# Three reorderings in the scan stage of a gated Mamba, MoE and attention block

## The edit

Three instructions or groups of instructions change their place; none is added or removed. On ScalarE, the copy of the turned gate moves from behind the decays of group 5 to behind those of group 7, and the copy of the last C (`c_last`, L618) and the decays of groups 6 and 7 so stand in front of it. On GpSimd, the last subtraction of the angles moves in front of the memsets of `v_ones`. In the queue of loads, the 514 KB of `kvs` (context, weights of keys and values, positions) move behind `mixers` (weights of B and C, 96 KB) and `consts_b` (40 KB).

```diff
             sp.dma_start(ident_f[:, :], consts).then_inc(ld_ident, 16)
-            sp.dma_start(kvs[:, :], kv).then_inc(ld_kv, 16)
             sp.dma_start(mixers[:, :], mixer_w).then_inc(ld_mixer, 16)
             sp.dma_start(consts_b[:, :], consts_bf).then_inc(ld_const, 16)
+            sp.dma_start(kvs[:, :], kv).then_inc(ld_kv, 16)
             sp.dma_start(x_in[:, :], x_own).then_inc(ld_x_wq, 16)
...
+            angles_less(TWO_PI_LO)
             ch.then(pool.memset(v_ones[:, :, :, :], 0.0))
             ch.behind()
             places = v_ones[:, :, :, :].rearrange("p k (a r s) c -> p (k a) r s c", r=2, s=4)
             for r in range(2):
                 at = r * 2 * HD + HD
                 ch.then(pool.memset(places[:, :, r, :, at:at + HD], 1.0), ones_ready)
-            angles_less(TWO_PI_LO)
             ch.then(pool.memset(m_wide[:, :, :], 0.0), m_zero)
...
                 if g == 5:
-                    act.wait_ge(ygate_turned, 1)
-                    ch.then(act.activation(y_gate[:, :], Y_T[:, 0:D], ACT.Copy, scale=-1.0), ygate_copied)
                     act.wait_ge(dbu_by_pool, 6)
                     ch.then(act.activation(c_last, DVE_BANK[:, 0:2 * T].rearrange("p (n l) -> p n l", n=2), ACT.Copy), c_copied)
+            act.wait_ge(ygate_turned, 1)
+            ch.then(act.activation(y_gate[:, :], Y_T[:, 0:D], ACT.Copy, scale=-1.0), ygate_copied)
```

## The program it belongs to

```python
# 1: selective scan over the context, gated by the normed rows (the stage of the change)
u      = silu(conv(in_proj_w @ ctx))
delta  = softplus(dt_proj_w @ (x_proj_w[:8] @ u) + dt_proj_b)
B, C   = x_proj_w[8:24] @ u, x_proj_w[24:] @ u          # 16 states each
state  = state * exp(delta * A) + (delta * u) * B       # step by step in time
y      = (sum over the 16 states of state * C + D * u) * silu(z),  z = layernorm(x)
x      = x + tanh(g_xattn[0]) * y
# 2: mixture of 8 experts (top 2) and a shared one, on layernorm(x)
x      = x + tanh(g_ffn[0]) * moe0(layernorm(x))
# 3: attention, 32 heads of 8, rotary angles; keys and values come from ctx
k, v   = split(ctx @ Wkv);  angles = positions * frequencies; cos and sin turn q and k
x      = x + tanh(g_xattn[1]) * (softmax(q k / sqrt(8)) v @ Wout + bout)
# 4: mixture of 8 experts (top 2)
x      = x + tanh(g_ffn[1]) * moe1(layernorm(x))
```

## Baseline

| what | value |
|---|---|
| median of three runs | 117.92 us (117.73 to 118.31) |
| the profiled execution | 117.76 us, span of its slowest core (core 1) 116.0 us |
| spans of the cores | 112.7 (core 3) to 116.0 us |
| busy shares of core 1 | TensorE 90%, ScalarE 61%, VectorE 59%, GpSimd 39% |
| granted TensorE clock, mean | core 1 0.985, core 3 1.000 |
| granted TensorE clock of core 1, 37.1 to 39.7 us and 39.7 to 42.3 us | 1.00 and 0.79 |
| VectorE's wait for decays at L809 | 3.6 us, once, on core 1 |
| the first matmul of the first experts on core 1 | 45.3 us |

### Profiler output for the unedited kernel

The page is one execution under the profiler, slowest core; times in us unless marked ns, Lnnn a source line. Parts: engine busy times, 40 slices in busy tenths (PEclk is TensorE's granted clock), DMA queues, the critical chain, the costliest instruction groups (busy, mean ns, idle before and its releaser), DMA issues.

```text
span 116.0 us, 2231 instructions; the slowest of 8 cores (112.7 to 116.0 us)
## 1 busy us (share of the span) xinstructions
PE 104.1 (90%) x797; PEld 70.1 (60%) x797; DVE 68.8 (59%) x174; ACT 71.2 (61%) x158; POOL 45.5 (39%) x85
## 2 busy tenths in 40 slices
PE   5799999994996298999999999889899999999990
PEld 2467734563885283666776975455676666557880
DVE  0094499889952835689545214859969745772101
ACT  4438599899918105859965963089999830833210
POOL 8996276999990799000000000646650000000000
PEclk9999999999999968999999999999999999999999
DMA  3979999999999996000324410000000000000001
GB/s 76 175 227 315 287 328 306 325 298 297 304 326 333 315 316 247 33 0 0 116 65 136 153 79 0 0 0 6 0 0 6 0 6 0 3 0 0 0 3 45
DMA packets 5547, 14.86 MB, mean 128 GB/s; under 512 B 720, under 2 KB 2384, under 8 KB 5464
## 3 DMA queue, kind: packets, MB, share of 16 engines
q1 hardware_dynamic: 5536, 14.72, 41.3%
HBM read 14.20 MB, written 0.52 MB: 127 GB/s over the span
## 4 chain that ended last, share of the span: by engine, by line
PE 63%; DVE 14%; ACT 11%; issue 5%; DMA 3%; POOL 1%; DVEq 0%; POOLq 0%
PE bank L1207 16%; PE bank L1229 11%; PE bank L1037 5%; DVE room L809 4%; PE bank L1162 4%; DMA firsts<-in_first 3%; PE bank L1313 3%; PE bank L1218 3%; PE bank L1092 3%; PE bank L1274 2%; ACT bank L585 2%; PE bank L1053 2%; PE bank L1303 2%; ACT room L685 2%; PE bank L1264 2%
## 5 line engine op out<-in xcount | busy, mean ns | idle before, releaser
L1207 PE MATMUL bank<-w_gu,xnt 128*128 128x384 f32 (+4 forms) x80 | 25.4, 462 | 0.0
L1207 PEld LDWEIGHTS bank<-w_gu,xnt 128*128 128x128 f32 x80 | 14.6, 189 | 8.1 <-issue 1.0
L1037 PE MATMUL bank<-warm 128*128 128x512 bf16 x47 | 14.0, 422 | 1.2 <-DVE mean_of L738 1.2
L942 DVE SCALAR_TENSOR_TENSOR experts_room<-experts_room,weight,bank 128x176 f32<-128x176 f32 (+9 forms) x25 | 7.7, 358 | 12.3 <-ACT experts_room L643 12.2
L1162 PE MATMUL bank<-ident_f,room 128*128 128x128 f32 x64 | 9.2, 293 | 5.0 <-POOL room L468 4.9
L1229 PE MATMUL bank<-w_down,experts_room 128*128 128x256 f32 (+1 forms) x56 | 13.6, 381 | 0.0
L1162 PEld LDWEIGHTS bank<-ident_f,room 128*128 128x128 f32 x64 | 8.2, 199 | 5.9 <-POOL room L468 5.8
L809 DVE TENSOR_TENSOR_SCAN room<-bank,room 128x512 f32<-128x512 f32 x8 | 9.4, 1214 | 3.7 <-ACT bank L585 3.6
L643 ACT ACTIVATE experts_room<-bank,rstd_m 128x384 f32<-128x384 f32 (+2 forms) x10 | 5.5, 554 | 9.8 <-PE bank L1207 9.8
L974 DVE TENSOR_REDUCE mx<-bank 128x2 f32<-128x512 f32 x16 | 9.9, 686 | 2.6 <-PE bank L1274 2.6
L343 POOL TENSOR_TENSOR room<-room,q_tables 128x128 f32<-128x128 f32 x2 | 0.8, 430 | 27.0 <-ACT room L680 27.0
(11 more groups left out here) (218 smaller groups left out, 191.3 us busy)
## 6 DMA issues: line engine op xcount, KB each, us to landing
w_gu<-in_gu SPq DMA_DIRECT2D x6, 768.0 KB, 14.5
w_down<-in_down SPq DMA_DIRECT2D x8, 384.0 KB, 15.1
k_stack<-scratch SPq DMA_DIRECT2D x9, 128.0 KB
w_gu<-in_gu SPq DMA_DIRECT2D x1, 777.0 KB, 11.1
w_gu<-in_gu SPq DMA_DIRECT2D x1, 776.0 KB, 15.4
kvs<-in_kv SPq DMA_DIRECT2D x1, 514.0 KB, 6.8
w_down<-in_down SPq DMA_DIRECT2D x2, 256.0 KB, 19.5
w_gu<-in_gu SPq DMA_DIRECT2D x1, 512.0 KB, 14.8
```

Of the source, the lines that this page charges most:

```text
L1037: pe.matmul(spare[:, 0:FILL], warm[:, 0:P], warm[:, 0:FILL], start=True, stop=True)
L1207: last = pe.matmul(banks[c % 2][:, 0:cols.stop - cols.start], xnt[:, e, :], w[:, e, cols], start=(e == 0), stop=(e == 1))
```

## Timing with the edit

Faster: a run takes 3.5% less time than it did.

The kernel with the change took 113.63 us (median of 4 runs, 112.89 to 114.82), the kernel before 117.83 us (median of 4, 117.67 to 118.31). The ratio is 0.965, with a 95% interval of 0.957 to 0.973. In the profiled execution the slowest core went from 116.0 to 111.5 us, and the mean span of the eight cores from 114.59 to 110.06 us.

The account below looks back on a forecast made before the run. The prediction took the kernel to be bound, where the change acts, by a chain of waits behind the gate's copy on ScalarE. Wait 3.20 us plus clock 0.45 gave 3.65 us saved, so 114.3 us, between 113.5 and 115.4.

Parts of the forecast that it names:

- The wait: End of the scan, groups 6 and 7: with the gate's copy moved, TensorE's idle 3.20 us goes, and no more.
- The clock behind the gap: TensorE's last 16 accumulating matmuls: without the idle time before them they take 2.06 us instead of 2.51, gaining 0.45 us.
- The sum: Whole kernel: TensorE's wait of 3.20 us and the clock's 0.45 us together save 3.65 us.
- The experts behind it should just start earlier: Experts after the scan: one TensorE-bound chain that should only start earlier, with no gain or loss of its own.
- The loads give nothing: Load queue: GpSimd's 0.74 us wait for the keys' weights is harmless, its products being wanted some 2 us later; no gain.
- The angles give nothing: GpSimd's angles: ready long before their sine in either order, so moving them gains nothing.
- Late weights as the way to the other side: Experts starting earlier: weights still arriving hold them back, eating all of the gain, 118.6 us; chance of slower 0.02.

## Looking back

### Why the prediction was right, and where its steps were off

The main cause is the order of two waits on ScalarE. The decays of the last two scan groups needed nothing new, but stood behind the copy of a gate that TensorE turns only after group 4, so ScalarE idled 3.05 us, VectorE 3.60 us, and TensorE 3.20 us behind them. With only that copy moved the kernel took 113.79 us on one chip, where the kernel before took 116.77 and 117.32, and 112.77 to 114.50 us on another, where the kernel before had a median of 117.48. With only the other two parts of the change it took 117.92. Below, the scan stage is the time from VectorE's first scan to its product with the gate.

- **The wait: right.** Forecast was that TensorE's wait of 3.20 us goes, and no more. At full clock, the scan stage takes 15.7 us with the wait (16.0 on the one such core of the kernel before) and 12.3 without it: 3.4 us. Where only one group of decays stood behind the gate it took 13.6.
- **The clock behind the gap: right in kind and for the core that it was read from; the other cores lost more.** The forecast gave it 0.45 us, from the slowest core, where the 16 matmuls behind the gap took 2.51 us against 2.06 at full clock. That core's scan stage took 16.16 us, and 12.34 on the slowest core after: 3.82, so 0.4 beside the wait. On another core the 16 matmuls took 3.57. Over the eight cores the stage took 16.98 us before, and 15.7 on cores where 12 matmuls on zeros filled the gap with no wait shortened: about 1.3 us. Of that, 0.1 remains after the change, on one core whose clock fell within the scan. In the time of the slowest core this share is not shown: with the gap filled the kernel took 117.27 and 117.73 us, as before.
- **The sum: near for its stage, and near in the total partly by luck.** The forecast was 3.65 us, and the time fell by 4.2. From the slowest core before to the slowest after (116.0 to 111.5 us) the scan stage gave 3.82 us, the step from the gate's product to the first experts 0.73 (3.00 to 2.27), and an earlier first scan 0.96 (26.15 to 25.19 us); the experts took 0.99 back. The last two nearly cancel, and neither was forecast. The start is chance as far as the runs show: on the 64 cores traced the first scan starts at 23.2 to 26.2 us, and five of the eight profiles have a core above 25.
- **"The experts behind it should just start earlier": not quite.** On cores 4 to 7 the clock fell to 0.81 among the first experts with TensorE busy throughout, and that stage took 30.8 us instead of 29.8, a mean of 0.48 us given back. Whether the change has a part in it is open: with only the gate's copy moved, no core's clock fell to that level in either profile.
- **The loads give nothing: right.** The first scan starts at 24.16 us before and 24.18 after. GpSimd's first use of the keys' load starts at 9.2 us before and 9.4 after, means of eight cores, and nothing waits for it.
- **The angles give nothing: wrong in the trace, not to be seen in the time.** The step looked only at when the angles are needed, and not at whom the instructions hold up. With the gate's copy moved and the angles still behind the memsets, VectorE's centring of the rows, ahead of the first experts, fell into them and took 0.70 us, or 1.58 on 5 of 16 cores; with the angles in front it took 0.38 to 0.45 on seven cores and 0.71 on one. From the gate's product to the first expert that is 2.5 or 3.5 us against 2.2 to 2.3. It is a matter of what meets what: with the angles and the loads moved and the gate's copy left, the centring fell beside later memsets and took 0.93 to 1.20 us on five of eight cores. As the kernels with and without this part took 113.63 and 112.8 to 114.5 us, partly on different chips, no gain from it can be claimed in the total.
- **Late weights as the way to the other side: did not occur.** The experts' stage takes 29.8 us at full clock with and without the change, although it starts 5 us earlier (at 38.9 us instead of 43.9 on average), so no weight was late. The 118.6 us given for this case is 0.7 more than the loss of all the gain, and no row was given for that.

### What to carry to other kernels

Look at each in-order queue for an instruction whose wait ends late but whose result is wanted later still, and ask what ready work stands behind it: here a 0.38 us copy held 3.4 us of the critical path. Price an idle gap of TensorE from all cores, not only the slowest, as the clock behind it differs; and don't book that gain in full, for the fall may turn up later. When instructions of GpSimd change their time, look at which instruction of VectorE they now run beside.

### What the runs showed of the hardware

- **VectorE beside GpSimd.** The centring of the rows (a subtraction with one float32 input and output in SBUF) took 0.35 us at the shortest, and 1.58 us when it started during a GpSimd instruction and a memset followed: it ended 0.14 us behind that memset. Which of the two came first shows on the memset too. On the 32 cores whose centring started during the angles' last instruction, with the gate's copy moved alone or with TensorE's gap filled, the memset took 1.09 to 1.10 us where the centring took 0.70 (21 cores), and 0.94 to 0.95 where it took 1.58 (11 cores). The Trainium skill, "SBUF — State Buffer", section "SBUF: two separate sides", has the two engines share one pair of ports as an exclusive lock, held for a whole instruction. It names instructions of VectorE in a 2-port mode, and those with two inputs in SBUF only against an instruction of GpSimd that reads SBUF. The trace agrees on the second kind: the sum of rows, with two such inputs, took 0.48 us beside the memset of 1.81 us, up to 0.54 beside the angles' first instruction (0.41 us), and 0.90 on the core where it started 0.11 us into their second (0.73 us). Both of these read SBUF. Whether the centring ran in a 2-port mode no row names.
- **A gap does not always lower the clock.** Behind 3.2 us of idle TensorE it fell to 0.50 on most cores and stayed at 1.00 on three of the sixteen traced with that gap unfilled. Behind the long centring (1.80 to 1.85 us idle) it fell on seven of eleven cores (31.2 to 31.3 us among the experts instead of 29.8) and stayed up on four. What tells these cores apart is open.
- **A fall with no gap.** The 0.81 of cores 4 to 7 after the change came with TensorE busy 2.00 of every 2 us, and lies between the levels of 0.50 and 1.00. In two other profiles a pair of cores ran at it from among the first experts almost to the end. Why it struck one die in that profile, and no core in the profile of the gate's copy moved alone on the other chip (clock 1.000 on all eight), was not tested.
